# Scores of layer one issued for two heads at once, in two quarters of the array's rows

## The chip, the cores and the metric

The kernel runs on one core of a Trainium2 chip. The metric is the device time of one execution in microseconds (us). The kernel before took 1154.85 us as the median of three runs (1152.0, 1154.85 and 1156.31). A core has a matrix engine (TensorE, PE in the profile, with its weight loads shown apart as PEld), a vector engine (DVE), a scalar engine (ACT), a general engine (POOL) and a queue for transfers (SP). Each runs its own instructions in order, and they wait for each other by semaphores.

## The reference, cut to what matters

The model has two layers over 8 sequences of 256 tokens and 256 features. Each layer normalises, computes a mixing branch `s` and a feed-forward branch `g`, and adds `s * silu(g)`. Layer zero is a linear attention with 32 heads and an int8 feed-forward. The change touches the attention of layer one:

```
Q, K, V = X @ W.T + b          # 16 heads of 16 numbers each
scores = Q K^T / sqrt(16)      # per head 256 x 256, causal mask
attn = softmax(scores); out = attn @ V, then @ Wo.T + bo
```

Beside it layer one's branch `g` is a mixture of eight experts, top two of them, and a shared expert. The kernel computes all nine experts for all tokens and weights them.

## The kernel before, in words

The program runs layer zero first, and from about 695 us of the profile's span on `layer_one`. This takes one sequence at a time, a "batch" of 256 tokens: batches 0 and 7 are written out, and batches 1 to 6 are a loop of the same body.

A batch is cut in 16 slots, one for each head (`SLOTS`). `ORDER` gives the head of a slot: 0, 2, 4, 6, 1, 3, 5, 7, and the same again plus 8. The keys and queries of eight heads lie in the 128 partitions, a quarter (32 partitions) for each two heads, so the heads of slots 0 and 1, of 2 and 3, and so on, lie in different quarters.

`scores(b, n)` makes one head's scores. Only the causal half is computed: keys 0 to 127 and 128 to 255 against the later 128 queries (256 columns), keys 0 to 127 against the first 128 queries (128 columns). Both have a contraction over one quarter of the array's rows and float32 operands. The profile shows each such matmul as two records of matmul and two of weight load. A third matmul, in bfloat16 over all rows, adds the causal mask (256 columns) and tells `scored`. A head's scores lie in one of three banks, 1 to 3 (`score_bank`), so they wait until the exponentials of the head that held the bank before have been read (`exp_done`).

From there a head goes through DVE (`head_max`, L1394 and L1395), ACT (`exps`, two exponentials with their row sums, L1591 and L1593), PE (`turn`, three transposes of the probabilities, L1745), DVE or ACT in turn (`copy_turn`) and, four heads at a time, PE (`product`, L1762, in slots 6, 10 and 14 and at the end).

Scores run two slots ahead: slot n issues those of slot n + 2. In the same slots stand the experts, in six units of three: `up(b, u, 0)` in slot 2u makes the first half of unit u in bank 7, six matmuls of 384 columns (L1682 to L1684). `up(b, u, 1)` in slot 2u + 1 makes the second half in bank 6. ACT and DVE make the hidden values of them (`tanhs`, `hidden_tanh`, `hidden`), PE transposes them into the same bank 6 in slot 2u + 2 (`turn_hidden`, L1797), ACT copies their high part out (`copy_hidden`, L1616), and DVE their low part (`low_hidden`, L1434). Only then is bank 6 free, and `up(b, u + 1, 1)` waits for that (`h_copied`). Slots 12 to 15 have the projections of the next batch and the sum over the experts. The order of each engine's work is written out by hand; no planner sets it.

Of the kernel before, what the change touches and what calls it, by code (L numbers as in the profile page):

```python
# [26 lines left out]
P = 128  # L27
BATCHES, SEQ, HID = 8, 256, 256
# [28 lines left out]
def wait(eng, sem, value):  # L57

    if isinstance(value, int) and value <= 0:
        return  # L60
    eng.wait_ge(sem, value)
# [947 lines left out]
ORDER = [8 * k + i for k in range(HEADS1 // 8) for i in (0, 2, 4, 6, 1, 3, 5, 7)]  # L1009
SLOTS = len(ORDER)  # L1010
# [3 lines left out]
def score_bank(n):  # L1014


    return 1 + (1 if n == SLOTS - 1 else n % 3)


def score_bank_before(n):  # L1020

    return {0: -4, 1: -1, 2: -2, SLOTS - 1: SLOTS - 3}.get(n, n - 3)


def layer_one(nc, bank, x, xn, acc, g16, ident, identb, ones, wqkv, wqkv_in, wo_d, bq_d, bk_d, bv_d, bo_d,
# [5 lines left out]
    def sb(name, shape, dt):  # L1031
        return ctx.enter_context(nc.sbuf_tensor(name, shape, dt))

    def sem(name):
        return ctx.enter_context(nc.semaphore(name))

    GE = EG * P
    HH = HEADS1 // 2
# [22 lines left out]
    causal = sb("causal", [P, 2 * P], BF16)  # L1061
# [12 lines left out]
    qm = sb("qm", [P, 2, CH, SEQ], F32)  # L1074
    kT = sb("kT", [P, CH, SEQ], F32)
# [19 lines left out]
    first = sb("first", [P, BT, EXPERTS], F32)  # L1095
# [44 lines left out]
    scored = sem("scored1")  # L1140
    max_done = sem("max_done")
    exp_done = sem("exp_done")
# [537 lines left out]
    def _(pe):  # L1680
# [5 lines left out]
        def turn_x(b):  # L1686
            wait(pe, xn_done, BT * b)

            wait(pe, s1_done, b - 1)
            for m in range(BT):  # L1690
                for c in range(CH):
                    last = pe.transpose(bank[0][:, c * SEQ + m * P:c * SEQ + (m + 1) * P],  # L1692
                                        xn[:, m, c * P:(c + 1) * P], ident[:])
            last.then_inc(xT_done, 1)

        def project_qk(b, f):

            if f == 0:
                pe.wait_ge(lo_done, b + 1)

                wait(pe, tu_done, UNITS * b)
            else:
                pe.wait_ge(q_done, 2 * b + 1)
                pe.wait_ge(k_done, 2 * b + 1)
            for i in range(2):
                w = slice(i * HID + f * P, i * HID + (f + 1) * P)
                for c in range(CH):
                    last = three(bank[7][:, i * SEQ:(i + 1) * SEQ], wqkv_hi[:, c, w], wqkv_lo[:, c, w],
                                 xh[:, c, :], xl[:, c, :], c == 0, c == CH - 1)
            last.then_inc(qk_proj, 1)  # L1710

        def project_v(b, t):

            if t == 0:
                pe.wait_ge(lo_done, b + 1)
            else:

                wait(pe, h_copied, UNITS * b)
            for c in range(CH):
                s = slice(t * P, (t + 1) * P)  # L1720
                last = three(bank[6 * t][:, 0:HID + EXPERTS], xh[:, c, s], xl[:, c, s],
                             wqkv_hi[:, c, 2 * HID:QKVR], wqkv_lo[:, c, 2 * HID:QKVR], c == 0, c == CH - 1)
            last.then_inc(v_proj, 1)

        def scores(b, n):
            if n % HH == 0:
                pe.wait_ge(q_done, 2 * b + n // HH + 1)
                pe.wait_ge(k_done, 2 * b + n // HH + 1)

            wait(pe, exp_done, SLOTS * b + score_bank_before(n) + 1)  # L1730
            h = ORDER[n]
            c, r = h // HH, slice(32 * (h % HH // 2), 32 * (h % HH // 2) + 32)
            out = bank[score_bank(n)]


            pe.matmul(out[:, 0:2 * P], qm[r, h % 2, c, P:SEQ], kT[r, c, :], start=True, stop=False)  # L1736
            pe.matmul(out[:, 2 * P:3 * P], qm[r, h % 2, c, 0:P], kT[r, c, 0:P], start=False, stop=False)  # L1737
            pe.matmul(out[:, P:3 * P], identb[:], causal[:], start=False, stop=True).then_inc(scored, 1)  # L1738

        def turn(b, n):  # L1740
            pe.wait_ge(exp_done, SLOTS * b + n + 1)
            wait(pe, turn_copied, SLOTS * b + n)

            for to, block in ((0, 2), (1, 0), (2, 1)):
                last = pe.transpose(bank[4][:, to * P:(to + 1) * P], prob[:, n % 4, block * P:(block + 1) * P],  # L1745
                                    ident[:])
            last.then_inc(turned, 1)

        def product(b, n):

            pe.wait_ge(turn_copied, SLOTS * b + n + 4)
            if n == 0:
                pe.wait_ge(v_read, 2 * b + 2)

                wait(pe, oS_done, b)
            if n == HH:
                pe.wait_ge(v_late_done, b + 1)
            for key in range(2):
                for i in range(4):
                    h = ORDER[n + i]  # L1760
                    c, r = h // HH, slice(32 * (h % HH // 2), 32 * (h % HH // 2) + 32)
                    last = pe.matmul(bank[5][r, c * SEQ + key * P:(c + 1) * SEQ], vm[:, key, h // 2, h % 2, :],  # L1762
                                     probT[:, (n + i) % RING, 2 * key * P:(2 + key) * P],
                                     start=(h % 2 == 0 and key == 0), stop=(h % 2 == 1 and key == 1))
            if n == SLOTS - 4:
                last.then_inc(pv_done, 1)

        def up(b, u, i):
            t, g = unit(u)
            if i == 0:  # L1770

                if u:
                    pe.wait_ge(tu_done, UNITS * b + u)
                else:
                    pe.wait_ge(q_done, 2 * b + 2)
                    pe.wait_ge(k_done, 2 * b + 2)
            else:

                if u:
                    pe.wait_ge(h_copied, UNITS * b + u)  # L1780
                else:
                    pe.wait_ge(v_read, 2 * b + 2)
                    pe.wait_ge(en_done, 2 * b + 2)
                    wait(pe, gy_done, b)
            if isinstance(b, int) and b == 0 and u < EX // EG:

                pe.wait_ge(w13_split, u + 1)
            for c in range(CH):
                s = slice(t * P, (t + 1) * P)
                last = three(bank[7 - i][:, 0:GE], xh[:, c, s], xl[:, c, s],  # L1790
                             w13_hi[:, g, c, i, :], w13_lo[:, g, c, i, :], c == 0, c == CH - 1)
            last.then_inc(w3_done if i else w1_done, 1)

        def turn_hidden(b, u):
            pe.wait_ge(h_done, UNITS * b + u + 1)
            for e in range(EG):
                last = pe.transpose(bank[6][:, e * P:(e + 1) * P], hh[:, e * P:(e + 1) * P], ident[:])  # L1797
            last.then_inc(h_turned, 1)
# [39 lines left out]
        def prologue():  # L1838
            turn_x(0)

            pe.wait_ge(ms_done, 1)
            pe.wait_ge(wqkv_split, 1)
            project_qk(0, 0)

            pe.wait_ge(wv_split, 1)
            project_v(0, 0)
            project_qk(0, 1)
            project_v(0, 1)
            scores(0, 0)
            scores(0, 1)  # L1850

        def body(b, first=False, last=False):
            for n in range(SLOTS):
                if n + 2 < SLOTS:
                    scores(b, n + 2)
                elif not last:
                    scores(b + 1, n + 2 - SLOTS)
                if n % 2 == 0 and n // 2 < UNITS:
                    up(b, n // 2, 0)
                if n % 2 == 0 and 1 <= n // 2 <= UNITS:  # L1860
                    turn_hidden(b, n // 2 - 1)
                if n % 4 == 2 and n >= 6:
                    product(b, n - 6)
                if n % 2 == 1 and n // 2 < UNITS:
                    up(b, n // 2, 1)
                turn(b, n)
                if n == 11 and not last:
                    turn_x(b + 1)
                if n == 0 and not first:
                    turn_sums(b - 1)  # L1870
                if n == 1 and not first:
                    project_out(b - 1)
                if n in (14, 15):
                    experts_sum(b, n - 14, last)
                if not last:
                    if n == 12:
                        project_qk(b + 1, 0)
                        project_v(b + 1, 0)
                    if n == 13:
                        project_v(b + 1, 1)  # L1880
                        project_qk(b + 1, 1)
            product(b, SLOTS - 4)
# [61 lines left out]
```

## Time and profile before

| what | value |
|---|---|
| median of three runs | 1154.85 us |
| the profiled execution | 1155.02 us, its span 1153.3 us |
| PE busy | 1122.6 us, 97% of the span |
| DVE, ACT, POOL busy | 729.3, 582.4, 315.0 us |
| one batch of layer one | 54.3 us |
| mean granted TensorE clock | 0.98 |

A profile is one execution. "Busy" is the time in which an engine has an instruction in work. Matmuls overlap their neighbours, so what one costs is read from start to start and not from its duration. In a timeline, rows of like instructions are merged (x3), and what stands in square brackets is the idle time of the engine just before it and what ended it.

### The profile page before, as it was taken

The numbers are of one execution on the slowest core, as the hardware profiler recorded it, in microseconds if no ns is written. First come the engines' busy times: TensorE is split into PE (matmuls) and PEld (weight loads), VectorE is DVE, ScalarE is ACT, GpSimd is POOL, SyncE is SP. The second block draws the span as 40 slices with busy tenths as digits, with TensorE's granted clock in tenths as the row PEclk, the third lists the DMA queues.
The fourth block names the chain that finished last, engine by engine and source line by source line (L and its number), as shares of the span: only waits on it lengthen the run. The fifth ranks groups of instructions, "written<-read, shape, count | busy, mean of one in ns | idle before, by whom it ended". The sixth has DMA issues, their size and how long they took to land. (4 is left out here: it accounts for less than half of the span.)

```text
span 1153.3 us, 24603 instructions
## 1 busy us (share of the span) xinstructions
PE 1122.6 (97%) x8480; PEld 951.8 (83%) x8480; DVE 729.3 (63%) x2013; ACT 582.4 (50%) x1427; POOL 315.0 (27%) x321
## 2 busy tenths in 40 slices
PE   5999999999999999999999988999999999999997
PEld 4888888888888888888888877788888888888886
DVE  7857656656566666666666556657575757576663
ACT  7545545455455554455455424545454545445453
POOL 7224323334243342243243235211010101111000
PEclk9999999999999999999999975899999999999999
DMA  5001001001001001001000004000000000000000
GB/s 203 1 1 47 2 1 46 0 0 45 0 0 45 0 0 45 0 0 45 0 0 1 1 1 142 1 1 11 1 9 0 9 0 9 9 0 9 0 10 10
DMA packets 10444, 20.46 MB, mean 18 GB/s; under 512 B 1312, under 2 KB 7328, under 8 KB 10400
## 3 DMA queue, kind: packets, MB, share of 16 engines
q1 hardware_dynamic: 10400, 19.88, 5.0%
q8 instruction: 26, 0.43, 0.2%
q14 instruction: 18, 0.15, 0.0%
HBM read 17.78 MB, written 2.10 MB: 17 GB/s over the span
## 5 line engine op out<-in xcount | busy, mean ns | idle before, releaser
L446 POOL TENSOR_TENSOR gated_lo<-gated,gated_hi 128x512 fp32r<-128x512 f32 x64 | 82.9, 1295 | 359.4 <-ACT gated_hi L550 359.4
L824 PE MATMUL bank<-xn_hi,w_hi 128*128 128x512 f32 x380 | 155.9, 410 | 0.9 <-ACT q L505 0.9
L824 PE MATMUL bank<-xn_lo,w_hi 128*128 128x512 f32 x380 | 149.2, 393 | 0.0
L824 PE MATMUL bank<-xn_hi,w_lo 128*128 128x512 f32 x380 | 148.3, 390 | 0.0
L631 DVE SCALAR_TENSOR_TENSOR gated<-th,bank 128x512 f32<-128x512 f32 x64 | 44.0, 687 | 129.6 <-ACT sq L555 125.2
L1591 ACT ACTIVATE prob<-bank,nmax 128x256 f32<-128x256 f32 x128 | 60.4, 472 | 125.7 <-DVE nmax L1395 125.6
L640 DVE TENSOR_TENSOR acc<-bank,acc 128x512 f32<-128x512 f32 x128 | 88.3, 689 | 47.2 <-PE bank L950 47.2
L611 DVE TENSOR_TENSOR aw<-bank,decay 128x256 f32<-128x256 f32 x256 | 106.4, 416 | 0.0
L913 PE MATMUL bank<-aw,v 128*64 128x256 f32 (+1 forms) x1024 | 98.6, 335 | 0.0
L618 DVE TENSOR_TENSOR q_lo<-q,q_hi 128x512 fp32r<-128x512 f32 x64 | 52.3, 818 | 64.8 <-ACT q_hi L509 64.6
L1736 PE MATMUL bank<-kT,qm 32*128 32x256 f32 x256 | 90.4, 433 | 0.0
L913 PEld LDWEIGHTS bank<-aw,v 128*64 128x64 f32 x1024 | 64.1, 138 | 27.4 <-issue 0.9
L824 PEld LDWEIGHTS bank<-xn_hi,w_hi 128*128 128x128 f32 x380 | 71.2, 187 | 16.6 <-ACT q L505 1.4
L824 PEld LDWEIGHTS bank<-xn_hi,w_lo 128*128 128x128 f32 x380 | 71.4, 188 | 15.9
L454 POOL TENSOR_TENSOR ssq<-ssq,sq 128x512 f32<-128x512 f32 x64 | 83.3, 1302 | 0.0
L824 PEld LDWEIGHTS bank<-xn_lo,w_hi 128*128 128x128 f32 x380 | 71.4, 188 | 10.2
L950 PE MATMUL bank<-wo_hi,gated_hi 128*128 128x256 f32 x256 | 74.4, 291 | 5.0 <-DVE acc L640 4.7
L531 ACT ACTIVATE v<-bank 128x512 f32<-128x512 f32 x64 | 38.2, 597 | 81.2 <-PE bank L876 81.2
L1682 PE MATMUL bank<-w_hi,xh 128*128 128x384 f32 x192 | 74.7, 389 | 0.4 <-DVE tu L1418 0.4
L894 PE MATMUL bank<-q_hi,k_hi 64*128 64x256 f32 (+1 forms) x512 | 74.7, 287 | 0.0
L1394 DVE TENSOR_REDUCE nmax<-bank 128x1 f32<-128x256 f32 x128 | 53.8, 420 | 32.7 <-PE bank L1738 32.2
L876 PE MATMUL bank<-w_hi,xn_hi 128*128 128x256 f32 x256 | 73.7, 288 | 0.0
(225 smaller groups left out, 3122.2 us busy)
## 6 DMA issues: line engine op xcount, KB each, us to landing
w_stage<-in_w SPq DMA_DIRECT2D x16, 640.5 KB, 4.8
w<-in_w SPq DMA_DIRECT2D x3, 768.0 KB, 5.9
x<-in_x SPq DMA_DIRECT2D x4, 512.0 KB, 6.3
out<-xo SPq DMA_DIRECT2D x8, 256.0 KB, 2.1
w<-in_w SPq DMA_DIRECT2D x1, 1152.0 KB, 9.9
wqkv<-in_wqkv SPq DMA_DIRECT2D x1, 776.0 KB, 9.9
w_out<-in_wo SPq DMA_DIRECT2D x1, 256.0 KB, 9.8
w_sc<-in_ffn_sc SPq DMA_DIRECT2D x1, 128.0 KB, 8.6
```

Of the source, the lines that this page charges most:

```text
L446: pool.tensor_tensor(gated_lo[:, s % 2, :], gated[:], gated_hi[:, s % 2, :].bitcast(F32), ALU.subtract).then_inc(gated_split, 1)
L454: pool.tensor_tensor(ssq[:, g * GROUP:(g + 1) * GROUP], ssq[:, g * GROUP:(g + 1) * GROUP], sq[:], ALU.add).then_inc(ssq_added, 1)
L611: dve.tensor_tensor(aw[:, j, 0:2 * P], bank[SCORE[j]][:, 0:2 * P], decay[:, head, :], ALU.mult)
L640: dve.tensor_tensor(part, bank[5][:], part, ALU.add).then_inc(acc_done, 1)
L824: last = pe.matmul(out, a[:, i, c, cols], b[:, c, toks], start=(c == 0 and a is w_hi and b is xn_hi), stop=(c == CH - 1 and a is w_lo))
L876: last = pe.matmul(bank[1 - i][:, m * 2 * P:(m + 1) * 2 * P], a[:, c, toks], b[:, :, c, 2 * P:3 * P], start=(c == 0 and a is xn_hi and b i ...
L894: part = pe.matmul(bank[SCORE[2 * b + h]][:, o:o + n], a[rows(h), keys:keys + P], m[rows(h), queries], start=(a is k_hi and m is q_hi), st ...
L913: last = pe.matmul(out, v[:, s // 2 % 2, 2 * b + tile, s % 2, r], cols, start=(tile == 0), stop=(tile == 1))
L950: last = pe.matmul(bank[5][:, m * HID:(m + 1) * HID], a[:, s % 2, toks], b[i][:], start=(a is gated_hi and b is wo_hi), stop=(a is gated_lo))
L1591: act.activation(prob[:, n % 4, 0:2 * P], s[:, 0:2 * P], ACT.Exp, bias=nmax[:, n, 1:2], accum_out=sums[:, 1, h:h + 1])
L1682: pe.matmul(out, a_hi, b_hi, start=first, stop=False)
L1736: pe.matmul(out[:, 0:2 * P], qm[r, h % 2, c, P:SEQ], kT[r, c, :], start=True, stop=False)
```

## The change

`scores` is now called in even slots only and makes two heads, n and n + 1. It waits for the banks of both, and then issues the 256-column matmuls of both heads, the 128-column ones of both, and the masks of both. So two matmuls that follow each other lie in different quarters of the rows and write different banks. The scores of slot n + 3 are issued in slot n and not in slot n + 1. The numbers of matmuls and of semaphore increments are as before. Nothing is changed in the code of the other engines.

```diff
         def scores(b, n):
             if n % HH == 0:
                 pe.wait_ge(q_done, 2 * b + n // HH + 1)
                 pe.wait_ge(k_done, 2 * b + n // HH + 1)
-
-            wait(pe, exp_done, SLOTS * b + score_bank_before(n) + 1)
-            h = ORDER[n]
-            c, r = h // HH, slice(32 * (h % HH // 2), 32 * (h % HH // 2) + 32)
-            out = bank[score_bank(n)]
-
-
-            pe.matmul(out[:, 0:2 * P], qm[r, h % 2, c, P:SEQ], kT[r, c, :], start=True, stop=False)
-            pe.matmul(out[:, 2 * P:3 * P], qm[r, h % 2, c, 0:P], kT[r, c, 0:P], start=False, stop=False)
-            pe.matmul(out[:, P:3 * P], identb[:], causal[:], start=False, stop=True).then_inc(scored, 1)
+            for m in (n, n + 1):
+                wait(pe, exp_done, SLOTS * b + score_bank_before(m) + 1)
+            for to, keys, tokens, first in ((slice(0, 2 * P), slice(0, SEQ), slice(P, SEQ), True),
+                                            (slice(2 * P, 3 * P), slice(0, P), slice(0, P), False)):
+                for m in (n, n + 1):
+                    h = ORDER[m]
+                    c, r = h // HH, slice(32 * (h % HH // 2), 32 * (h % HH // 2) + 32)
+                    pe.matmul(bank[score_bank(m)][:, to], qm[r, h % 2, c, tokens], kT[r, c, keys],
+                              start=first, stop=False)
+            for m in (n, n + 1):
+                pe.matmul(bank[score_bank(m)][:, P:3 * P], identb[:], causal[:], start=False, stop=True)\
+                    .then_inc(scored, 1)
...
             scores(0, 0)
-            scores(0, 1)
 
         def body(b, first=False, last=False):
             for n in range(SLOTS):
-                if n + 2 < SLOTS:
-                    scores(b, n + 2)
-                elif not last:
-                    scores(b + 1, n + 2 - SLOTS)
+                if n % 2 == 0:
+                    if n + 2 < SLOTS:
+                        scores(b, n + 2)
+                    elif not last:
+                        scores(b + 1, n + 2 - SLOTS)
```

The diff moves PE's instructions alone. The first place is an odd slot with experts (slot 3, and 5 and 9 alike). In the kernel before, the end of slot 2 and the beginning of slot 3 read so on PE; `hh` are the hidden values, `prob` the probabilities, `kT,qm` the scores, `causal,identb` the mask, and `w_hi,xh` and its like the second half of a unit:

```order
L1797 MATMUL bank<-ident,hh 128x128 [waits h_done]
L1797 MATMUL bank<-ident,hh 128x128 x2
L1745 MATMUL bank<-ident,prob 128x128 [waits turn_copied,exp_done]
L1745 MATMUL bank<-ident,prob 128x128 x2
L1736 MATMUL bank<-kT,qm 128x256 [waits exp_done]
L1737 MATMUL bank<-kT,qm 128x128
L1738 MATMUL bank<-causal,identb 128x256
L1682 MATMUL bank<-w_hi,xh 128x384 [waits w13_split,h_copied]
L1683 MATMUL bank<-w_lo,xh 128x384
```

In the changed kernel the same place on PE reads:

```order
L1801 MATMUL bank<-ident,hh 128x128 [waits h_done]
L1801 MATMUL bank<-ident,hh 128x128 x2
L1749 MATMUL bank<-ident,prob 128x128 [waits turn_copied,exp_done]
L1749 MATMUL bank<-ident,prob 128x128 x2
L1682 MATMUL bank<-w_hi,xh 128x384 [waits w13_split,h_copied]
L1683 MATMUL bank<-w_lo,xh 128x384
```

The scores no longer stand between the transposes of the hidden values and the matmul that waits for `h_copied`.

The second place is slot 12 on PE, where the scores of the batch's last two heads are issued. Before, with the transposes of the next input (`xn`) ahead, and only one head's scores:

```order
L1692 MATMUL bank<-ident,xn 128x128 x3
L1736 MATMUL bank<-kT,qm 128x256 [waits exp_done]
L1737 MATMUL bank<-kT,qm 128x128
L1738 MATMUL bank<-causal,identb 128x256
L1797 MATMUL bank<-ident,hh 128x128 [waits h_done]
```

In the changed kernel, there:

```order
L1692 MATMUL bank<-ident,xn 128x128 x3
L1738 MATMUL bank<-kT,qm 128x256 [waits exp_done]
L1738 MATMUL bank<-kT,qm 128x256
L1738 MATMUL bank<-kT,qm 128x128 x2
L1741 MATMUL bank<-causal,identb 128x256 x2
L1801 MATMUL bank<-ident,hh 128x128 [waits h_done]
```

The row says `exp_done` in both, but the value has moved: slots 14 and 15 use banks 3 and 2, which slots 11 and 13 held before, so the pair waits for slot 13's exponentials, where slot 14's scores alone waited for slot 11's.

## Rows read from the trace of the kernel before

**Rows 1.** The page, part 1: busy time, share of the span, instructions.

```profile
PE 1122.6 (97%) x8480; PEld 951.8 (83%) x8480; DVE 729.3 (63%) x2013; ACT 582.4 (50%) x1427; POOL 315.0 (27%) x321
```

**Rows 2.** Busy time in one batch's stretch: length, engines, clock, DMA.

```profile
770.00:824.30 54.30, 54.25 (x396) 45.60 (x392) 35.73 (x119) 27.48 (x104) 6.58 (x12) 1.00 0.02 6
```

**Rows 3.** Timeline, slots 8 to 10 of one batch: start, us, engine, line.

```profile
850.71 0.49 PE L1797 MATMUL bank<-ident,hh 128*128 128x128 f32 x3
...
851.04 0.49 PE L1745 MATMUL bank<-ident,prob 128*128 128x128 f32 x3
...
851.24 0.49 ACT L1616 ACTIVATE hT_hi<-bank 128x384 fp32r<-128x384 f32 x1 [0.81 <-PE bank L1797]
...
851.46 0.69 PE L1736 MATMUL bank<-kT,qm 32*128 32x256 f32 x2
...
851.76 0.56 DVE L1434 TENSOR_TENSOR hT_lo<-bank,hT_hi 128x384 fp32r<-128x384 f32 x1 [1.28 <-ACT hT_hi L1616]
...
851.99 0.38 PE L1737 MATMUL bank<-kT,qm 32*128 32x128 f32 x2
...
852.30 0.28 PE L1738 MATMUL bank<-causal,identb 128*128 128x256 bf16 x1
...
852.37 0.44 PE L1682 MATMUL bank<-w_hi,xh 128*128 128x384 f32 x1
...
852.65 0.34 PE L1683 MATMUL bank<-w_lo,xh 128*128 128x384 f32 x1
...
852.83 0.33 PE L1684 MATMUL bank<-w_hi,xl 128*128 128x384 f32 x1
...
853.93 0.69 PE L1736 MATMUL bank<-kT,qm 32*128 32x256 f32 x2
```

**Rows 4.** Timeline of PE, layer zero's scores, two heads in two row halves.

```profile
405.69 0.28 PE L894 MATMUL bank<-q_lo,k_hi 64*128 64x256 f32 x2
405.81 0.28 PE L894 MATMUL bank<-q_hi,k_lo 64*128 64x256 f32 x2
```

**Rows 5.** Timeline, slot 10, which has a product, to slot 11.

```profile
855.96 0.49 PE L1797 MATMUL bank<-ident,hh 128*128 128x128 f32 x3
...
856.38 0.86 PE L1762 MATMUL bank<-probT,vm 128*32 128x256 f32 x16
...
857.02 0.56 DVE L1434 TENSOR_TENSOR hT_lo<-bank,hT_hi 128x384 fp32r<-128x384 f32 x1 [1.29 <-ACT hT_hi L1616]
...
857.17 0.55 PE L1745 MATMUL bank<-ident,prob 128*128 128x128 f32 x3
...
857.65 0.69 PE L1736 MATMUL bank<-kT,qm 32*128 32x256 f32 x2
```

**Rows 6.** Timeline, end of slot 13's exponentials on ACT, beginning of slot 12 on PE.

```profile
860.42 0.20 ACT L1593 ACTIVATION_READ_ACCUMULATOR prob<-bank,nmax 128x1 f32 x1
860.51 0.69 PE L1736 MATMUL bank<-kT,qm 32*128 32x256 f32 x2
```

**Rows 7.** Timeline of PE, the last batch's slots 14 and 15.

```profile
1134.38 0.52 PE L1745 MATMUL bank<-ident,prob 128*128 128x128 f32 x3 [0.34 <-DVE probT L1400]
...
1136.23 0.52 PE L1745 MATMUL bank<-ident,prob 128*128 128x128 f32 x3 [0.55 <-ACT probT L1599]
```

**Rows 8.** Busy times as in rows 2, of short stretches with their clock.

```profile
676.00:680.00 4.00, 2.44 (x21) 2.47 (x22) 2.69 (x8) 0.00 (x0) 2.93 (x4) 0.98 0.00 0
...
720.00:724.00 4.00, 4.00 (x15) 3.48 (x14) 1.64 (x5) 2.19 (x10) 0.00 (x0) 0.50 0.00 0
...
1133.00:1136.00 3.00, 2.34 (x24) 1.39 (x24) 1.55 (x4) 2.19 (x10) 0.00 (x0) 1.00 0.00 0
```

**Rows 9.** Timeline of PE near 677 and 721 us.

```profile
677.56 0.36 PE L950 MATMUL bank<-wo_hi,gated_hi 128*128 128x256 f32 x1 [1.80 <-DVE acc L640]
...
721.08 0.52 PE L1683 MATMUL bank<-w_lo,xh 128*128 128x384 f32 x1
721.40 0.52 PE L1684 MATMUL bank<-w_hi,xl 128*128 128x384 f32 x1
```

## The prediction

> **What bounds the kernel now.** I read the busy shares first: PE works 97% of the span, DVE 63% [rows 1]. Then one batch of layer one by itself: of 54.3 us PE is busy for 54.25, DVE for 35.7 and ACT for 27.5, at the full clock of 2.4 GHz [rows 2]. So here the end is set by PE's stream of matmuls, and what PE saves is a gain until it has to wait for DVE or ACT. How far that is can't be read from busy shares. It needs the timeline of single slots, which I read third [rows 3, 5, 6].
>
> The reader should see one thing in rows 3. The low part of the hidden values ends at 851.76 + 0.56 = 852.32 us, and the matmul that waits for it (L1682, second half of the next unit) begins at 852.37. It is just in time, and what filled PE until then were the scores of one head.
>
> **What a head's scores cost PE.** From starts in rows 3: three transposes take 851.04 - 850.71 = 0.33 us when more of full width follows, but 0.42 when scores follow (851.46 - 851.04), so going over to a quarter of the rows costs 0.09. The 256 columns take 0.53, the 128 columns 0.31, and from the mask to L1683 are 0.35, of which the step of the L1682 between (0.18, as 852.65 to 852.83) would be there anyway. Sum: 0.09 + 0.53 + 0.31 + 0.17 = 1.10 us, for two heads 2.20.
>
> **What a pair will cost.** That two matmuls in different rows run at once is seen in layer zero: two matmuls of 256 columns, in the two halves of the rows and two banks, begin within a step of 0.12 us for both [rows 4], and 0.12 us is not enough for 512 columns one after the other (at 2.4 GHz 0.21). Those are rounded operands in one pass and halves. For float32 in several passes the nearest row is the product: 16 records, which are four heads in four quarters of the columns, take from 856.38 to 857.17, 0.79 us [rows 5]. One head's share in series, by the steps of rows 3, would be some 0.74 (0.53 + 0.31, less the 0.10 that I take for the exposed second weight load), thus 3 us for four. So float32 quarters do overlap, though of columns; quarters of rows in float32 no row shows. Bounds for the pair: 1.10 + 0.12 for the second mask (a step of 256 columns in one pass [rows 4]) + 0.02 = 1.24 if they overlap fully, and 2.2 if they don't at all. I take 1.24, as both nearest rows overlap. Saved: 0.96 a pair, eight pairs in a batch: 7.7 us.
>
> **What becomes late.** Three places.
>
> First, slots 3, 5 and 9. With T the start of the hidden values' transposes, their low part is ready for PE at T + 1.66, 852.37 - 850.71 [rows 3]. In the new order PE has only the three transposes of the probabilities behind T + 0.33 and stands before the waiting matmul at T + 0.66. The chain in between is PE to ACT (0.49) to DVE (0.56) with the latency of the transposes, and neither engine does anything for the scores in it that could go away. So PE waits 1.00 us, which is more than the pair saves. Three times: 3.0 us. Queued behind that matmul are the rest of the unit, the transposes and all later scores, so DVE and ACT feel it as well.
>
> Second, slots 7 and 11, where the product stands between. There the low part is ready at 857.02 + 0.56 = 857.58, T + 1.62, with the same 0.05 T + 1.67. PE gets there at T + 1.21 + 0.39 = 1.60, with 0.39 for the transposes behind the product (0.48 less the 0.09 to the scores) [rows 5]. 0.07 each, 0.14 together.
>
> Third, slot 12. Its pair waits for slot 13's exponentials, whose own scores were issued at slot 10. Before, slot 10 began at 853.93 [rows 3], slot 13's exponentials ended at 860.42 + 0.20 = 860.62, and slot 12 began at 860.51 [rows 6]. Slot 11 loses its scores (1.10), slot 10 grows by 0.14, slot 11's wait adds 0.07: PE arrives at 859.62. The chain on DVE and ACT begins behind slot 10's matmuls, so it moves by the same 0.14, to 860.76, or 0.05 later for PE. Wait: 1.19. A part may come back, since slot 13's scores are there earlier; DVE takes them in its order behind slot 10's hidden values, so I count 0.1 for it: 1.1 us.
>
> For waits too small to be worked out singly (probabilities of an even slot, `h_done`) I take 0.2, between 0 and 0.8. Sum of the waits: 3.0 + 0.14 + 1.1 + 0.2 = 4.4 us.
>
> **The sum.** A batch of the loop gains 7.7 - 4.4 = 3.3, and I take 3.2 as these waits can touch one another. Batches 1 to 6: 19.2 us. Batch 0: at its first slot the pair waits for slot 0's exponentials before the experts' matmuls are issued, where only slot 3's scores did before. Maximum, exponentials and latencies are some 1.6 us of which nothing is hidden, so 3.2 - 1.6 = 1.6, and in part at half clock, where PE's steps are longer and its waits shorter; between 0 and 5. Batch 7: its slots 12 to 15 hold no projections, PE waits there for DVE and ACT already (0.34 and 0.55) [rows 7], and what the pairs save there only lengthens these waits: seven pairs save 6.7, the waits of slots 3 to 12 take 4.4 or more, the rest goes into that chain. 0, between -2 and 2. Layer zero, the transfers and the tail are untouched. Together 20.8, say 21 us.
>
> The profiled execution took 1155.02 us with a span of 1153.3, 0.2 above the median of 1154.85. 1155.0 - 21 = 1134 us.
>
> **The rivals.**
> (a) The heads do not overlap, as four passes in a quarter of the rows serialise. Then a pair costs between 1.9 (one entry and one return saved) and 2.2, so a batch saves 0 to 2.4 us, while the waits behind the hidden values stay, as they don't depend on the pair's price. With the middle, 1.2 - 4.4 = -3.2 a batch: slower by 3.2 x 7 = 22, 1177 us. It decides from a pair's price of 2.20 - 4.4 / 8 = 1.65. For it: no row of float32 in row quarters. Against it: rows 4 and 5.
> (b) The waits feed each other. PE's wait for the low part delays the next unit's matmuls, with them ACT's tanh and DVE's products, and the next low part; if DVE and ACT in their fixed order then need about 5.2 us for two slots, as now, nothing is left: 1155 us. For it: ACT's and DVE's chain from slot 10 to slot 13's exponentials is 6.7 us long. Against it: both have free time, 18 and 27 us a batch [rows 2].
> (c) The waits are hidden, because the low part gets ready earlier on an emptier PE. Then 7.7 a batch, up to 60 us: 1095. Against it: rows 3 show no slack in that chain which PE's scores make.
> (d) The clock. It fell to 1.2 GHz behind a stretch with 2.44 us of work in 4, in it an idle time of 1.80 [rows 8, 9], and in 720 to 724 us it still was at that level with PE busy throughout [rows 8]. There a step of 384 columns takes 0.32 us [rows 9] and not 0.17. The changed kernel has idle times of 1 us, several in a batch. If a fifth of layer one (434 us of PE's work) ran at that level, with steps up to 0.32 / 0.17 as long, it would be slower by up to 60 us, with half of it in other waits 30: about 1165 behind the gain of 21. Against it: 0.66 us of idle time in 3 us left the clock at 1.00 near the end, from 1133 us on [rows 8].
> The Trainium skill has a rule on this side, in "TensorE: Matmul & The Clock Gate", section "A second HAM failure mode: psum-queue depth-cycling": short idle times between groups of matmuls, over and over, make the clock go back and forth. By that rule case (d) would be what happens, and its time is the one worked out above. The trace agrees only for the longer idle time at 677 us and not for the shorter ones at the end, so I give it a small chance.
>
> **How the numbers follow.** Forecast 1134 us, chance 0.73, with a range of its own from 1126 to 1143 (small waits 0 to 0.8, first and last batch). (a) 0.07, (b) 0.10, (c) 0.05, (d) 0.05. The range for all is 1122 to 1149: it leaves out (a), (d), most of (b) and half of (c). What can be told from no change is about 0.5%, 5.8 us. Faster by more than that: 0.73 of the forecast, 0.05 of (c) and 0.03 of (b) that keeps a little, 0.81. Within: 0.07. Slower: (a) and (d), 0.12.
>
> **What would show it right or wrong.** Right: the 256-column matmuls of two heads beginning together, with the next step about 0.53 us later for both; a batch of 51 us; before L1682 in odd slots idle time that DVE's low part (`hT_lo`) ends, 1 us long in slots 3, 5 and 9 and near none in 7 and 11; and before the scores of slot 12 about 1 us that ACT's `prob` ends. PE's busy share should fall to some 90% in layer one, DVE's and ACT's rise. Wrong: single steps of 0.53 for each head (a); ACT's `hT_hi` waiting for hidden values that themselves came late (b); odd slots without idle time (c); a clock under 1.00 in the middle of layer one (d).

## The result and the profile after

The changed kernel took 1127.51 us (median of 4 runs, 1124.41 to 1130.61), against 1154.07 for the kernel before in the same comparison. The ratio is 0.978, with a 95% interval of 0.976 to 0.980. The forecast was 1134 us, with a range of 1122 to 1149.

The page of the changed kernel, part 1 (its span is 1122.7 us), answers to [rows 1]. Below it is one batch's stretch, which answers to [rows 2]:

```profile
PE 1060.9 (94%) x8480; PEld 904.5 (81%) x8480; DVE 722.4 (64%) x2013; ACT 582.6 (52%) x1427; POOL 315.1 (28%) x321
```

```profile
814.52:865.67 51.15, 47.83 (x390) 40.73 (x388) 35.27 (x120) 27.52 (x103) 6.58 (x12) 1.00 0.02 5
```

PE's busy time in a batch went from 54.25 to 47.83 us, and 3.3 us of idle time have appeared. DVE's and ACT's work is as before. (Busy time counts a matmul to its modelled end, and the prices below are read from start to start, so the two do not add up alike.)

The timeline of the changed kernel, slots 2 to 4 of a batch, answers to [rows 3] (start, us, engine, line; L1801 transposes the hidden values, L1749 the probabilities, L1738 is the scores, L1741 the masks):

```profile
818.82 0.49 PE L1801 MATMUL bank<-ident,hh 128*128 128x128 f32 x3
819.15 0.49 PE L1749 MATMUL bank<-ident,prob 128*128 128x128 f32 x3
819.35 0.49 ACT L1616 ACTIVATE hT_hi<-bank 128x384 fp32r<-128x384 f32 x1 [2.64 <-PE bank L1801]
819.87 0.56 DVE L1434 TENSOR_TENSOR hT_lo<-bank,hT_hi 128x384 fp32r<-128x384 f32 x1 [1.40 <-ACT hT_hi L1616]
820.48 0.44 PE L1682 MATMUL bank<-w_hi,xh 128*128 128x384 f32 x1 [0.84 <-DVE hT_lo L1434]
...
821.63 0.49 PE L1749 MATMUL bank<-ident,prob 128*128 128x128 f32 x3
822.05 0.92 PE L1738 MATMUL bank<-kT,qm 32*128 32x256 f32 x8
...
822.90 0.39 PE L1741 MATMUL bank<-causal,identb 128*128 128x256 bf16 x2
823.05 0.42 PE L1682 MATMUL bank<-w_hi,xh 128*128 128x384 f32 x1
...
823.31 0.34 PE L1683 MATMUL bank<-w_lo,xh 128*128 128x384 f32 x1
823.49 0.34 PE L1684 MATMUL bank<-w_hi,xl 128*128 128x384 f32 x1
```

Two things are to be seen. All eight score records, two heads with both sizes, take 822.90 - 822.05 = 0.85 us, which is what one head took alone (0.53 + 0.31 in [rows 3]). And L1682 in the odd slot begins 820.48 - 818.82 = 1.66 us behind the hidden values' transposes, to the hundredth what it was before, but PE has nothing to do for the last of it. (The idle time of 0.84 counts from the modelled end of the matmuls; from start to start the loss is 1.00.)

PE's waits in the changed kernel from 770 to 1060 us: engine and what it waits for, us in total, times, longest. The same view of the kernel before shows no row there.

```profile
PE bank L1682 <- DVE hT_lo L1434: 12.6, 17, 0.8
PE bank L1738 <- ACT prob L1593: 5.9, 6, 1.0
```

By stretches, in three profiles of each kernel, the time went as follows, in us (two profiles of each were made in the experiments). A batch is counted as ended where the product with `w_out` behind it begins on PE. Batches 1 to 6 are the mean of the six in the first profile:

| stretch | before | changed | forecast |
|---|---|---|---|
| to the first scores | 707.3, 707.3, 705.7 | 704.7, 707.6, 707.5 | 0 |
| batch 0 | 68.5, 66.8, 70.2 | 59.2, 61.6, 59.3 | -1.6 |
| batches 1 to 6, each | 54.25 | 51.06 | -3.2 |
| batch 7 | 44.5, 44.5, 44.5 | 45.0, 44.9, 45.8 | 0 |

In means of the three that is 8.5 + 6 x 3.19 - 0.7 = 26.9 us, as measured (26.6).

Where in a batch do the 3.2 us lie? From the hidden values' transposes of slot 2 to those of slot 12 the kernel before took 861.48 - 833.88 = 27.60 us and the changed one 846.21 - 818.82 = 27.39, though five pairs fall in there. So the waits eat nearly all of those five, and the gain of a batch, 26.66 to 23.76 us, is made by the three pairs in the rest of it.

### The profile page after: what moved, and what is told of

Read it like the earlier page. It is cut to its first block and busy times, and to the rows that moved or that the text cites. A ratio compares the mean times of both kernels' runs of the same rounds, so it can differ in the third digit from the quotient of the medians.

```text
span 1122.7 us, 24623 instructions
## 1 busy us (share of the span) xinstructions
PE 1060.9 (94%) x8480; PEld 904.5 (81%) x8480; DVE 722.4 (64%) x2013; ACT 582.6 (52%) x1427; POOL 315.1 (28%) x321
## 5 line engine op out<-in xcount | busy, mean ns | idle before, releaser
L640 DVE TENSOR_TENSOR acc<-bank,acc 128x512 f32<-128x512 f32 x128 | 88.3, 690 | 44.6 <-PE bank L950 44.5
L1682 PE MATMUL bank<-w_hi,xh 128*128 128x384 f32 x192 | 74.2, 386 | 19.7 <-DVE hT_lo L1434 19.5
L824 PEld LDWEIGHTS bank<-xn_lo,w_hi 128*128 128x128 f32 x380 | 71.4, 188 | 10.3
L505 ACT ACTIVATE q<-bank 128x512 f32<-128x512 f32 x64 | 38.4, 600 | 66.9 <-PE bank L824 64.5
L555 ACT ACTIVATE sq<-bank 128x512 f32<-128x512 f32 x64 | 38.3, 598 | 66.7 <-PE bank L913 66.7
```

What stands on the lines that cost most here:

```text
L640: dve.tensor_tensor(part, bank[5][:], part, ALU.add).then_inc(acc_done, 1)
L824: last = pe.matmul(out, a[:, i, c, cols], b[:, c, toks], start=(c == 0 and a is w_hi and b is xn_hi), stop=(c == CH - 1 and a is w_lo))
L1682: pe.matmul(out, a_hi, b_hi, start=first, stop=False)
```

## The experiments

The theory: a pair saves nearly all of one head's time on PE because the two heads overlap; the new place costs three kinds of waits, of which the low part of the hidden values is the largest. Rivals: the place and not the overlap brings the gain; the waits can't be taken away, since DVE and ACT set the period (the time from one pair to the next).

### e1_serial: the new place without the overlap

```diff
-            for to, keys, tokens, first in ((slice(0, 2 * P), slice(0, SEQ), slice(P, SEQ), True),
-                                            (slice(2 * P, 3 * P), slice(0, P), slice(0, P), False)):
-                for m in (n, n + 1):
...
             for m in (n, n + 1):
...
+                out = bank[score_bank(m)]
+                pe.matmul(out[:, 0:2 * P], qm[r, h % 2, c, P:SEQ], kT[r, c, :], start=True, stop=False)
+                pe.matmul(out[:, 2 * P:3 * P], qm[r, h % 2, c, 0:P], kT[r, c, 0:P], start=False, stop=False)
+                pe.matmul(out[:, P:3 * P], identb[:], causal[:], start=False, stop=True).then_inc(scored, 1)
```

> The changed kernel with the same early, paired place in even slots, but the first head's three matmuls all before the second's, so that the mask over all rows stands between two heads and nothing can overlap. My theory (overlap saves 0.96 us a pair, the new place costs 4.4 us a batch): nothing is saved and the waits stay, so a batch is about 54.3 + 4.4 = 58.7 us less what the waits already in the old order hide, some 58; the time is 1155 + 7 x 4 = 1183 us, between 1172 and 1190. Rival (the gain comes from the place, not from the overlap): at or under 1150 us. In the profile the wait of L1682 for hT_lo in slots 3, 5 and 9 stays 1.0 us.

Measured: 1189.32 us (1187.12 to 1193.62), ratio to the kernel before 1.032, 1.029 to 1.035, inside the expected range. A batch took 58.53 us. Its timeline of PE at a pair and the odd slot behind it:

```profile
835.16 0.69 PE L1737 MATMUL bank<-kT,qm 32*128 32x256 f32 x2
835.69 0.38 PE L1738 MATMUL bank<-kT,qm 32*128 32x128 f32 x2
836.00 0.28 PE L1739 MATMUL bank<-causal,identb 128*128 128x256 bf16 x1
836.22 0.69 PE L1737 MATMUL bank<-kT,qm 32*128 32x256 f32 x2
836.75 0.38 PE L1738 MATMUL bank<-kT,qm 32*128 32x128 f32 x2
...
838.25 0.49 PE L1798 MATMUL bank<-ident,hh 128*128 128x128 f32 x3
...
839.90 0.44 PE L1682 MATMUL bank<-w_hi,xh 128*128 128x384 f32 x1 [0.84 <-DVE hT_lo L1434]
```

Each head takes its 0.84 us again, and the wait for hT_lo is the same (839.90 - 838.25 = 1.65). So the new place alone costs 4.3 us a batch, and the overlap brings 58.53 - 51.06 = 7.5. The rival falls. One of the loop's batches holds a stretch of lower clock, 3.4 us from 929.4 on, and took 59.89 us. Its row, with the clock third from the end:

```profile
928.00:932.00 4.00, 4.00 (x23) 3.82 (x23) 1.84 (x5) 1.29 (x5) 0.00 (x0) 0.68 0.00 0
```

### e2_bank: slot 15 in bank 1

```diff
-    return 1 + (1 if n == SLOTS - 1 else n % 3)
+    return 1 + n % 3
...
-    return {0: -4, 1: -1, 2: -2, SLOTS - 1: SLOTS - 3}.get(n, n - 3)
+    return {0: -1, 1: -3, 2: -2}.get(n, n - 3)
```

> The changed kernel with the bank of slot 15 moved from 2 to 1 (plainly n modulo 3), so that the pair of slots 14 and 15 waits for slot 12's exponentials and not slot 13's. If the wait at slot 12 is a cost of its own (my third term, 1.1 us a batch), it goes and a batch takes 50.0 us: 7 to 9 us faster than the changed kernel, 1119 us. Rival: what is behind it is late as well (the low part of the next input, xl, which comes through ACT behind the same exponentials), then a new wait of some 0.9 us stands before the first projection in slot 12 (L1682 <- DVE xl), a batch gains 0.1 to 0.2 us and the time 1 to 2 us: 1126.

Measured: 1126.84 us (1125.94 to 1128.59), ratio to the kernel before 0.977, 0.975 to 0.979. A batch took 51.06, as in the changed kernel. The rival holds. In the changed kernel slot 12 has this wait:

```profile
845.13 0.92 PE L1738 MATMUL bank<-kT,qm 32*128 32x256 f32 x8 [0.98 <-ACT prob L1593]
```

and with the other bank this one instead:

```profile
852.50 0.38 PE L1682 MATMUL bank<-xh,wqkv_hi 128*128 128x256 f32 x1 [0.68 <-DVE xl L1367]
```

The wait at slot 12 is real, but what stands behind it is as late. In the loop it costs nothing that could be had back alone. In batch 7, which has no next input, the other bank did gain: 43.6 us against 44.9 to 45.8.

### e3_up and e4_up_tanh: fill the wait for the low part

```diff
-                if n % 2 == 0 and n // 2 < UNITS:
-                    up(b, n // 2, 0)
                 if n % 2 == 0 and 1 <= n // 2 <= UNITS:
                     turn_hidden(b, n // 2 - 1)
...
                 turn(b, n)
+                if n % 2 == 0 and n // 2 < UNITS:
+                    up(b, n // 2, 0)
```

e4_up_tanh moves DVE's step as well:

```diff
                 if n % 2 == 1 and n // 2 < UNITS:
+                    hidden_tanh(b, n // 2)
                     hidden(b, n // 2)
...
-                if n % 2 == 0 and n // 2 < UNITS:
-                    hidden_tanh(b, n // 2)
```

> Only the first half of e4_up_tanh: the first half of a unit is issued behind the transposes, and DVE's step on it stays where it was, ahead of the next head's maximum. The wait for the low part goes, and by the theory PE then waits for the hidden values (DVE is held up by a tanh that is late in its slot), 0.5 to 0.85 us in four slots, and 1.3 at slot 12: a batch 50.4 us, 1123 us. Rival (the place of the matmuls on PE is all that matters): as e4_up_tanh, 49.0 and 1110.

> The changed kernel with the first half of each experts' unit (up(b, u, 0)) issued at the end of its even slot, behind the transposes of the hidden values and of the probabilities, and DVE's step on it (hidden_tanh) one slot later. Six matmuls of 1.05 us now stand between the hidden values' transposes and the matmul that waits for their low part. My theory (this wait is what eats the pair's gain in slots 3, 5 and 9): the wait of L1682 for hT_lo is gone; a part comes back as PE waiting for the hidden values themselves (h_done), as less stands between the second half and their transposes, 0.4 to 1.2 us in four slots. A batch 49.0 us, against 51.1, and 1109 us in all. Rival (the wait only moves, PE waits as long for the hidden values): a batch of 51, 1127 us.

Measured: e3_up 1129.82 us (1127.38 to 1130.43), ratio 0.980, 0.978 to 0.982, a batch 50.50; e4_up_tanh 1110.64 us (1109.11 to 1112.97), ratio 0.962, 0.960 to 0.964, a batch 48.9. The wait for hT_lo is gone from both. What stands there now, in one batch of e3_up:

```profile
827.13 0.55 PE L1801 MATMUL bank<-ident,hh 128*128 128x128 f32 x3 [0.25 <-DVE hh L1426]
832.57 0.55 PE L1801 MATMUL bank<-ident,hh 128*128 128x128 f32 x3 [0.69 <-DVE hh L1426]
...
849.28 0.92 PE L1738 MATMUL bank<-kT,qm 32*128 32x256 f32 x8 [1.22 <-ACT prob L1593]
```

and in one of e4_up_tanh:

```profile
824.97 0.55 PE L1800 MATMUL bank<-ident,hh 128*128 128x128 f32 x3 [0.33 <-DVE hh L1426]
830.53 0.55 PE L1800 MATMUL bank<-ident,hh 128*128 128x128 f32 x3 [1.03 <-DVE hh L1426]
840.79 0.55 PE L1800 MATMUL bank<-ident,hh 128*128 128x128 f32 x3 [0.19 <-DVE hh L1426]
```

Moving PE's matmuls alone turns the wait for the low part into one for the hidden values, and the wait at slot 12 grows from 0.98 to 1.22. It gains 0.6 us a batch; the whole run, expected at 1123 us, was not faster than the changed kernel's, and its last batch took 46.1 us. DVE's order decides: `hidden_tanh` (L1418), which waits for ACT's tanh, stood ahead of the next head's maximum. DVE's waits for that tanh from 770 to 1060 us, in e3_up and then in e4_up_tanh (us in total, times, longest):

```profile
DVE tu L1418 <- ACT th L1609: 11.3, 18, 1.3
DVE tu L1418 <- ACT th L1608: 4.7, 6, 0.8
```

With it behind the maximum, the wait at slot 12 is gone too, and 1.6 us more a batch are had back.

### e5_order, e7_order_bank and e6_order_single: the rest of the order, with and without pairs

On top of e4_up_tanh, DVE's three steps go from behind `head_max` and `copy_turn` to the head of their slot, and PE's product from behind `turn_hidden` to the head of its slot:

```diff
             for n in range(SLOTS):
...
+                if n == 4 and not first:
+                    finish(b - 1)
+                if n == 2 and not last:
+                    layer0_branch(b + 1)
+                if n == 6 and not last:
+                    moments(b + 1)
                 if n + 2 < SLOTS:
                     head_max(b, n + 2)
...
             for n in range(SLOTS):
+                if n % 4 == 2 and n >= 6:
+                    product(b, n - 6)
                 if n % 2 == 0:
                     if n + 2 < SLOTS:
                         scores(b, n + 2)
```

e7_order_bank has e2_bank's banks as well, and e6_order_single has the same order around the single-head `scores` of the kernel before.

> As the last, and what is then ahead of the hidden values is cleared: the product goes to the head of its slot on PE, where it fills the time until the hidden values are there, and DVE does its work for the neighbouring batches (branch, moments, finish) at the head of slots 2, 4 and 6. Theory: PE is full again but for about 1 us a batch: a batch 47.2 us (54.3 - 7.7 = 46.6 would be all of the pairs' saving), 1096 us. Rival: DVE and ACT set a period of their own near 5 us for two slots in the experts' part; then a batch stays near 49 and the time near 1109.

> e5_order with slot 15's bank moved as in e2_bank. Slot 12's wait for slot 13's exponentials is only 0.15 us now by my count, so 0.1 us a batch and some 0.5 us in the last: 1095 us, 1.5 less than e5_order. Rival: as much as the 1.1 us a batch that it was worth when it stood alone, 1088 us.

> The same order of all else as in e5_order, but with the scores as in the kernel before: one head a slot, no overlap. It says what the order alone is worth. Theory: nearly nothing, since PE was full before: a batch 53.7 to 54.0 us (the 0.3 of small waits goes), 1149 to 1153 us. Rival (the order itself brings the time, and not room for the pair): under 1135 us.

| kernel | median us | lowest, highest | ratio to before, interval | a batch |
|---|---|---|---|---|
| e5_order | 1095.61 | 1094.94, 1096.24 | 0.950, 0.948 to 0.952 | 46.91 |
| e7_order_bank | 1093.53 | 1093.06, 1094.30 | 0.948, 0.946 to 0.950 | 46.90 |
| e6_order_single | 1144.33 | 1142.11, 1146.17 | 0.991, 0.989 to 0.994 | 53.14 |

One batch of e5_order (46.90 us long) and, in the same columns, 53.10 us of e6_order_single, a batch's length:

```profile
810.00:856.90 46.90, 46.34 (x390) 40.45 (x389) 35.84 (x120) 27.76 (x104) 6.58 (x12) 1.00 0.02 6
```

```profile
820.00:873.10 53.10, 53.10 (x390) 45.15 (x390) 36.46 (x119) 28.06 (x103) 6.58 (x12) 1.00 0.01 5
```

The one idle time of PE left in that batch of e5_order:

```profile
819.58 0.44 PE L1681 MATMUL bank<-w_hi,xh 128*128 128x384 f32 x1 [0.56 <-DVE hT_lo L1434]
```

So DVE and ACT do not set a fixed period in the experts' part: two slots there, from hidden values to hidden values, took 5.52 us on average in the kernel before, 5.48 in the changed one and 4.91 in e5_order (812.77 to 837.30, five times). The waits of the changed kernel were a matter of order. The order alone, with single heads, is worth 54.25 - 53.14 = 1.1 us a batch, more than the 0.3 to 0.6 that I expected. Some 0.25 of it is seen in slot 12, where the first projection begins 0.29 us behind the start of the probabilities' transposes (858.39 to 858.68) and not 0.54 (861.81 to 862.35). Besides, all four products of a batch now stand right before scores, where one did, so PE goes over from full width to quarters 16 times and not 19. What that is worth was not measured by itself. So its time is also under what I expected, 1144 against 1149 to 1153. Pairs in this order are worth 53.14 - 46.91 = 6.2 us a batch, twice what they brought in the old order. The bank of slot 15 brought 2.1 us in all, and none of it in the batches of the loop: the profiles of e5 and e7 differ in batch 7 (42.6 and 40.6 us) and in batch 0 (59.0 and 53.1). Of the latter, 4.8 us are only moved, as the first scores began at 704.0 and 708.8. e7_order_bank is the fastest kernel that I found, 5.2% under the kernel before.

### The first batch and its clock: before_again, before_third, after_again, after_third, e8_fill

The first four are the two kernels unchanged. They took 1153.32 and 1155.16 us (before) and 1129.86 and 1128.30 us (changed), one run each. e8_fill is e7_order_bank with idle gaps filled:

```diff
+        def fill(n):
+            for _ in range(n):
+                pe.matmul(bank[5][:, 0:P], identb[:], identb[:], start=True, stop=True)
...
             turn_x(0)
+            fill(16)
...
             project_v(0, 0)
+            fill(10)
...
             scores(0, 0)
+            fill(12)
```

> The kernel before again. If its long stretch of half clock (44 us about the change of layers) is its own, it is there again with a first batch of 68 us. Rival: it changes from run to run, and is shorter or longer by 10 us or more.

> The changed kernel again, for its clock and its first batch. In its first profile the first batch took 59.2 us against 68.5 before, 9.3 us less, where I had put 1.6, with 17 us of half clock about the change of layers against 44 before. If that is the changed kernel's doing, the half clock is again near 17 us and the first batch near 59. Rival: it changes from run to run; then the half clock lies anywhere from 15 to 45 us and the first batch between 59 and 66.

> The kernel before a third time, for the clock of its first batch. From the start of the first scores on, the single-head kernels so far had 20.5 and 10.2 us at 1.2 GHz and a first batch of 68.5 and 66.8. If heads one at a time hold the lower clock longer, again 10 us or more, and 66 or more.

> The changed kernel a third time. So far 3.4 us at 1.2 GHz from the first scores on, twice, and a first batch of 59.2 and 61.6. If pairs bring the clock back sooner, again 3.4 us and 59 to 62; if it was chance, 10 us and 64 or more.

> e7_order_bank with 38 matmuls more on PE, whose result nobody reads (128 columns, bfloat16): 16 in the wait for the first low part of the input, 10 in the wait for the first keys, 12 behind the first pair of scores, all at the change of layers. Theory: the first batch's time hangs on how long the lower clock lasts about there (17 to 44 us so far), and idle time holds it there; with the gaps filled the clock is back at 2.4 GHz earlier, by 5 to 10 us of half clock, worth half of that: 1090 us. Rival: the state is decided before, by layer zero's last steps, or isn't moved by such small matmuls: 1093.5 us or up to 1 more for the matmuls' own time.

Two stretches about the first batch, in before_again and then in after_again, with the granted clock as the third number from the end:

```profile
703.00:714.00 11.00, 10.40 (x45) 8.93 (x46) 6.20 (x28) 5.78 (x15) 8.31 (x3) 0.68 0.56 204
714.00:728.00 14.00, 12.27 (x56) 10.04 (x55) 9.74 (x25) 6.34 (x25) 5.12 (x7) 0.76 0.00 1
```

```profile
703.00:714.00 11.00, 8.73 (x44) 7.72 (x45) 6.44 (x28) 5.87 (x15) 8.25 (x3) 0.66 0.55 199
714.00:728.00 14.00, 10.79 (x70) 8.45 (x69) 10.70 (x27) 8.03 (x32) 5.15 (x7) 1.00 0.01 1
```

About the change of layers (670 to 730 us) the kernel before had 44.4, 37.5 and 34.1 us at the 1.2 GHz level, and the changed one 17.1, 30.7 and 30.7. So the short stretch of its first profile was not the changed kernel's doing: after_again's rival holds. From the first scores to the end of batch 0, the kernel before had 17.1, 10.2 and 13.7 us (the expectation of before_third has 20.5 for the first, which is too much), the changed one 3.4 in each of three profiles. Between these two kernels that difference was there every time. That pairs as such do it is not shown: e5_order and e2_bank, both with pairs, had 10.2 us, e3_up and e4_up_tanh 6.8, e8_fill 7.4, e7_order_bank 3.4; of those without overlap e1_serial had 7.6 and e6_order_single 10.2.

The clock is not all that varies there. Batch 0 was longest in before_third (70.2 us), which did not have most of the lower clock. In it PE stood still for 4.49 us:

```profile
710.98 3.45 POOL L1233 TENSOR_TENSOR w_lo<-w,w_hi 128x1536 fp32r<-128x1536 f32 x1 [1.11 <-ACT w_hi L1565]
711.19 3.26 DVE L1479 CAST topf<-topi 128x4 f32<-128x4 uint32 x1
716.97 0.87 PE L1745 MATMUL bank<-ident,prob 128*128 128x128 f32 x3 [4.49 <-DVE probT L1400]
```

A cast of four numbers a partition, which took 0.17 us in before_again and after_again, took 3.26 here and ended with POOL's step (714.45 and 714.43). One small DVE step lasted 3.3 to 3.4 us in the same way in every profile of the kernel before and in after_again, where PE lost 1.7 us by it, but in neither other profile of the changed kernel: in the first, DVE was through with these steps just as POOL's began (709.68). What decides it is when the two meet, and no run here sets that.

e8_fill took 1094.91 us (1094.71 to 1096.38), 1.4 more than e7_order_bank. Its clock:

```profile
684.00:700.00 16.00, 8.97 (x80) 8.02 (x80) 9.27 (x22) 6.47 (x9) 5.84 (x11) 1.00 0.37 122
703.00:714.00 11.00, 6.87 (x54) 5.73 (x53) 9.56 (x34) 4.49 (x15) 8.61 (x7) 0.93 0.25 89
714.00:728.00 14.00, 13.70 (x90) 11.56 (x89) 10.13 (x31) 9.88 (x37) 1.66 (x3) 0.76 0.01 2
```

It was high ahead of layer one, but it had already risen at 684.0 us, before the first filling matmul (692.3), and it fell again at 701.0, for 3.4 us, and at 714.7, for 6.8. The theory that filling these gaps brings the clock back for good has failed. Nor was the time that the clock had before the first scores worth anything: they began 4.9 us earlier than in e7_order_bank (703.9 and 708.8), batch 0 took 5.1 us longer (58.2 and 53.1), and it ended at 762.1 and 761.9 us.

## Why the prediction was right, point by point

The pair's price. Forecast 1.24 us, taken from the columns of the product and from layer zero's halves [rows 4, 5]. Measured: 0.09 to go over (822.05 - 821.63, less 0.33), 0.85 for the scores, and 0.41 from the first mask to L1683, less the step of 0.18 between, 0.23: 1.17 in all. So a pair saves 1.03, and a batch 8.2 if all eight pairs save as much; the three pairs outside the experts' part saved 2.9, 0.97 each. Float32 in quarters of the rows overlaps fully, which was the open bound. e1_serial shows the other side of it.

The wait for the low part. Forecast T + 1.66 against T + 0.66, 1.00 lost in slots 3, 5 and 9. Measured 820.48 - 818.82 = 1.66 in slot 3 and the same in slot 5, and 1.71 in slot 9:

```profile
835.00 0.53 PE L1801 MATMUL bank<-ident,hh 128*128 128x128 f32 x3
836.71 0.44 PE L1682 MATMUL bank<-w_hi,xh 128*128 128x384 f32 x1 [0.56 <-DVE hT_lo L1434]
```

Slots 7 and 11: forecast 0.07, and the profile shows no idle time there; L1682 begins there at T + 1.72 (829.57 to 831.29) and T + 1.66 (840.41 to 842.07), 0.12 and 0.06 behind the forecast arrival at T + 1.60. Right in place and size.

Slot 12. Forecast 1.1 us until slot 13's exponentials; measured an idle time of 0.98 by the modelled end of the matmuls. Right, but as a separate cost it was wrongly understood: e2_bank takes it away and nothing is gained in the loop. The forecast of the batch wasn't touched by that, its reading as something to be had back would have been.

The small waits. Forecast 0.2. From a batch's gain of 3.19 and a saving of 8.2 all waits together are 5.0, with 3.0, 0.1 and 1.1 accounted for: 0.8 for the rest, the upper end. It and the undersized saving cancel each other, and a batch came out as forecast (3.2 and 3.19). That it agrees to the hundredth is luck.

The sum. The term that was mis-sized is batch 0: forecast 1.6 us with an upper end of 5, measured 8.5. The wait that I had there is real; the changed kernel's first pair behind the start waits for slot 0's exponentials:

```profile
707.48 1.14 PE L1738 MATMUL bank<-kT,qm 32*128 32x256 f32 x8 [1.55 <-ACT prob L1593]
```

What I left at "in part at half clock" is more than I allowed for. The lower level lasted 10.3 us less on average (13.7 and 3.4). PE's steps are near twice as long at that level [rows 9], so up to 5 us of the 8.5 can come from there. A DVE step held up beside POOL cost PE 4.5 us in one profile of the kernel before and 1.7 in one of the changed kernel, so some 0.9 in the means; the forecast had no term for it. That leaves 2.5 us or more for the pairs, where I had 1.6. No run holds the clock still, so the split stays an estimate. The 6.9 us by which batch 0 was missed, less 0.7 in batch 7, are near the distance of 6.5 between 1134 and 1127.5. That a batch 0 so far off its own bound of 5 left the total in the range is owed to the loop, whose six batches were right.

The rivals. (a), no overlap, is e1_serial's mechanism: forecast 1177, its kernel took 1189. A pair taken one after the other cost 0.09 + 0.84 + 0.22 + 0.85 + 0.12 = 2.12 by its rows, so it saved 0.6 us a batch where I had put 1.2, the waits were 5.0 and not 4.4, and the last batch lost 7.7 us (52.2 and 44.5) and not 3.2. (b) and (c) fell by the batches' 51.06 us, though in the experts' part alone (b) has the size right: two slots took 5.48 us after 5.52. Its cause, the engines' period, fell with e5_order. (d) did not happen in the middle of the changed kernel. In e1_serial it did once, for 3.4 us and 1.4 us of time, and in the last batch of the changed kernel it did in one profile of three (after_third, 1106.7 to 1110.1 us, with a batch 7 of 45.8 us and not 45.0 or 44.9). What made the clock fall in just these places no run shows; it is small. The sum under (d) is wrong as well: a fifth of 434 us at 0.32 for 0.17 is 77 us more and not 60, so with half of it 1172 and not 1165, outside the range either way. The Trainium skill's rule on it ("TensorE: Matmul & The Clock Gate", section "A second HAM failure mode: psum-queue depth-cycling") speaks of a clock that swings again and again with short idle times; the loop of the changed kernel, with its idle times of up to 0.98 us, kept a clock of 1.00, and only single stretches as in e1_serial look like it.

## What to carry to other kernels

A merged step saves on its own engine what rows of like work show, but it also leaves its old place: look at what it used to cover there, and count the wait from start to start. Here 8.2 us saved a batch gave 3.2, and 7.3 once other work had been put in the gap (1.1 of these the new order gives without pairs too). Of the 4.1 between, 1.6 came from moving one step on DVE, whose order had been made for the old places. A wait that is seen is not one that can be had back; e2_bank's 1 us only passed to the next in line.

## What the runs showed of the hardware

- Two float32 matmuls in different quarters of the rows and two banks cost as much as one: 0.85 us for two heads of 256 and 128 columns, where one took 0.84.
- The granted clock fell to the 1.2 GHz level about the change of layers in every profile, and how long it stayed there from the first scores on differed between profiles of one kernel by up to 6.8 us (10.24 and 17.07). Batch 0, where it lies, is the stretch that the forecast missed most, by 6.9 us.
- A DVE cast of 128x4 numbers took 0.17 us in before_again and 3.26 in before_third, where a POOL TENSOR_TENSOR of 128x1536 ran from 710.98 to 714.43 and the cast ended at 714.45.
